# Half of the expert weights split in the prologue, chunk norms and selection reordered, layers 2 and 3 swapped in the tail

## What was changed

Twelve of the 24 matrices are split in the prologue. They are loaded into the part of `acc` that holds no sums yet, ScalarE copies the high parts between its normalisations, VectorE subtracts, and SyncE stores the low parts; VectorE clears that part of `acc` afterwards. The first six batches then split the other twelve, two each where there were four. Chunks 0 and 1 are normalised ahead of the selection, whose one-hots get a tile of their own for each of the four columns; TensorE does the selection behind pair 4 and the transposes of its rows behind pair 8. The scores are split in two portions. In slots without messages layer 2's first half goes ahead of layer 3's.

```diff
-            sels = sb(pa, "sels", [P, 2, STEPS], F32R)
+            sels = sb(pa, "sels", [P, TC, STEPS], F32R)
...
+            HW = 12
+            raw_a = [acc[:, n * KC * D:(n + 1) * KC * D] for n in range(HW)]
+            low_at = [t[:].rearrange("p c e -> p (c e)")[:, n * KC * D:(n + 1) * KC * D] for t in (src_r, dst_r) for n in range(2)]
...
                 load_x(CH - 1)
+                for u in range(HW):
+                    sp.dma_start(raw_a[u].rearrange("p (k h) -> p k h", k=KC),
+                                 (w1, w2, wo)[u % 3][u // 3].rearrange("(k p) h -> p k h", p=P)).then_inc(raw_in_a[u], 16)
+
+                def store_low(u):
+                    sp.wait_ge(low_a, u + 1)
+                    sp.dma_start(wl_ap[u % 3 * NE + u // 3], low_at[u % 4].bitcast(F32)).then_inc(low_out_a[u % 4], 16)
...
+                per = HW // (CH - 1 - XB)
                 for c in range(XB, CH - 1):
                     load_x(c)
+                    for u in range((c - XB) * per, (c - XB + 1) * per):
+                        store_low(u)
                 sp.wait_ge(rows_out, 48)
+                for n in range(4):
+                    sp.wait_ge(low_out_a[n], 16 * (HW // 4))
...
-                A(acc[:], ones[:, 0:1].broadcast_to([P, NB * MW]), ACT.Copy, scale=0.0).then_inc(zeroed, 1)
+                A(acc[:, HW * KC * D:], ones[:, 0:1].broadcast_to([P, NB * MW - HW * KC * D]), ACT.Copy, scale=0.0).then_inc(zeroed, 1)
...
                     if u >= 1:
                         turned(u - 1)
+                    if u >= LC // 2 and u % 2 == 0 and (u - LC // 2) // 2 < HW // 2:
+                        for n in range(2):
+                            w = (u - LC // 2) // 2 * 2 + n
+                            act.wait_ge(raw_in_a[w], 16)
+                            nc.scalar.copy(wh[:, w % 3 * NE + w // 3, :], raw_a[w]).then_inc(high_a, 1)
...
                     if u == LC // 2:
-                        pe.wait_ge(evac, 1)
-                        for c in range(TC):
-                            for h in range(H):
-                                mm = nc.tensor.transpose(bank[c // 2][:, (c % 2 * H + h) * P:(c % 2 * H + h + 1) * P],
-                                                         dclamp[:, h, c * P:(c + 1) * P], ident[:])
-                            mm.then_inc(rowt_done, 1)
+                        selection()
+                    if u == LC:
+                        rows_turned()
...
+                inverse(0)
+                statistics(1)
+                inverse(1)
                 for c in range(TC):
...
-                inverse(0)
-                statistics(1)
+                statistics(2)
+                inverse(2)
...
+                def low_parts(first, last):
+                    for u in range(first, last):
+                        dve.wait_ge(high_a, u + 1)
+                        after(dve, low_out_a[u % 4], 16 * (u // 4))
+                        V.tensor_tensor(low_at[u % 4], raw_a[u], wh[:, u % 3 * NE + u // 3, :].bitcast(F32), ALU.subtract).then_inc(low_a, 1)
...
-                inverse(1)
-                statistics(2)
-                inverse(2)
+                statistics(3)
+                inverse(3)
                 for c in range(0, TC, 2):
                     dve.wait_ge(rowt_done, c + 2)
                     V.tensor_copy(rows_sb[:, c:c + 2, :], bank[c // 2][:].rearrange("p (c e) -> p c e", e=TE)).then_inc(rowt_copied, 1)
-                statistics(3)
-                inverse(3)
-                statistics(CH - 3)
-                inverse(CH - 3)
-                statistics(CH - 2)
-                inverse(CH - 2)
+                low_parts(0, 2)
+                statistics(4)
+                inverse(4)
+                low_parts(2, 6)
+                statistics(5)
+                inverse(5)
                 statistics(CH - 1)
                 inverse(CH - 1)
+                low_parts(6, HW)
+                dve.wait_ge(low_a, HW)
+                link(V.memset(acc[:, 0:HW * KC * D], 0.0))
+                split_q(0, 4)
...
+                split_q(4, CH - 4)
...
-            NW = 3 * NE
+            NW = 3 * NE - HW
             PER = -(-NW // LEAD)
...
+                    if k is None and two:
+                        layer_2(*two, 0)
                     if three_:
                         layer_3(*three_, 0)
-                    if two:
-                        layer_2(*two, 0)
                     if k is not None:
+                        if two:
+                            layer_2(*two, 0)
                         messages(k, 2)
```

More of the change, by code:

```diff
@@ L174, in graph_mixture @@
             dst_l = sb(pa, "dst_l", [P, 1], F32)
-            rows_s = sb(pa, "rows_s", [P, ROW], F32)
-            rows_d = sb(pa, "rows_d", [P, ROW], F32)
-            msg_g = sb(pa, "msg_g", [P, MW], F32)
+            rows_s, rows_d, msg_g = below[:, 0:ROW], over[:, 0:ROW], limit[:, 0:MW]
             prod_g = sb(pa, "prod_g", [P, Q], F32)
@@ L195, in graph_mixture @@
             table_out = [sem(f"table_out{c}") for c in range(CH)]
+            HW = 12
+            raw_in_a = [sem(f"raw_in_a{n}") for n in range(HW)]
+            high_a, low_a, low_out_a = sem("high_a"), sem("low_a"), [sem(f"low_out_a{n}") for n in range(4)]
+            raw_a = [acc[:, n * KC * D:(n + 1) * KC * D] for n in range(HW)]
+            low_at = [t[:].rearrange("p c e -> p (c e)")[:, n * KC * D:(n + 1) * KC * D] for t in (src_r, dst_r) for n in range(2)]
             PAIRS = [(c, i, min(2, CHUNK[c] - i)) for c in range(CH) for i in range(0, CHUNK[c], 2)]
@@ L365, in _, with selection, rows_turned @@
                 nc.tensor.matmul(bank[5][:, TC:2 * TC], ones[:], npair[:], start=True, stop=True).then_inc(pref_done, 1)
-                pe.wait_ge(dprime, 1)
-                for c in range(TC):
[L368 to L372, removed]
+                def selection():
+                    for c in range(TC):
+                        pe.wait_ge(sel_ready, c + 1)
+                        for n, lhs in enumerate((src_r[:, c, 0:P], src_r[:, c, P:TE], dst_r[:, c, 0:P], dst_r[:, c, P:TE],
+                                                 t_fs[:, c:c + 1].broadcast_to([P, P]))):
+                            mm = nc.tensor.matmul(bank[n][:, 0:STEPS], lhs, sels[:, c, :], start=(c == 0), stop=(c == TC - 1))
+                        mm.then_inc(sel_used, 1)
+                def rows_turned():
+                    pe.wait_ge(evac, 1)
+                    for c in range(TC):
+                        for h in range(H):
+                            mm = nc.tensor.transpose(bank[c // 2][:, (c % 2 * H + h) * P:(c % 2 * H + h + 1) * P],
+                                                     dclamp[:, h, c * P:(c + 1) * P], ident[:])
+                        mm.then_inc(rowt_done, 1)
                 def turn(u):
@@ L396, in _ @@
                 pe.wait_ge(bn_var, 1)
+                pe.wait_ge(dprime, 1)
                 for u in range(len(PAIRS) + 1):
@@ L488, in _ @@
                     link(V.tensor_scalar(below[:], iota_s[:], t_en[:, c:c + 1], None, ALU.is_lt))
-                    if c >= 2:
-                        dve.wait_ge(sel_used, c - 1)
-                    V.scalar_tensor_tensor(out=sels[:, c % 2, :], in0=iota_s[:], scalar=t_st[:, c:c + 1], in1=below[:],
+                    V.scalar_tensor_tensor(out=sels[:, c, :], in0=iota_s[:], scalar=t_st[:, c:c + 1], in1=below[:],
                                            op0=ALU.is_ge, op1=ALU.mult).then_inc(sel_ready, 1)
-                inverse(0)
-                statistics(1)
+                statistics(2)
+                inverse(2)
                 dve.wait_ge(sel_used, TC)
@@ L519, in _, with split_q @@
                 last.then_inc(evac, 1)
-                inverse(1)
-                statistics(2)
-                inverse(2)
+                def low_parts(first, last):
[3 more added lines that the diff above has]
+                        V.tensor_tensor(low_at[u % 4], raw_a[u], wh[:, u % 3 * NE + u // 3, :].bitcast(F32), ALU.subtract).then_inc(low_a, 1)
+                def split_q(c, n):
+                    dve.wait_ge(q_copied, 2 * (c + n))
+                    b = slice(c * LC, min((c + n) * LC, NB))
+                    qp = q_parts[:].rearrange("p (b t q) -> p b t q", t=3, q=Q)[:, b]
+                    link(V.tensor_copy(qp[:, :, 0, :], q_keep[:, b]))
+                    link(V.tensor_tensor(q_rest[:, b], q_keep[:, b], qp[:, :, 0, :], ALU.subtract))
+                    link(V.tensor_copy(qp[:, :, 1, :], q_rest[:, b]))
+                    link(V.tensor_tensor(q_keep[:, b], q_rest[:, b], qp[:, :, 1, :], ALU.subtract))
+                    link(V.tensor_copy(qp[:, :, 2, :], q_keep[:, b]))
+                statistics(3)
+                inverse(3)
                 for c in range(0, TC, 2):
@@ L621, in graph_mixture @@
             low = h_lo[:].rearrange("p l u k t -> p (l u k t)").rearrange("p (n w) -> p n w", w=KC * D)
-            NW = 3 * NE
```

(18 more changed lines are left out.)

## What the kernel has to compute

```python
n = _layernorm(x)                                   # 6250 x 256
q = n @ W_dis.T * 0.25                              # 16 scores a node
E = jnp.sum(q[src] * q[dst], axis=-1)
aij, rij = jax.nn.relu(E), jax.nn.relu(-E)
A_sum, R_sum = segment_sum(aij, dst), segment_sum(rij, dst)
XeA_sum = segment_sum(n[src] * aij[:, None], dst)
x = x + (XeA_sum + n * R_sum[:, None]) / (A_sum + R_sum + 0.01)[:, None]

y = _layernorm(x)
w = softmax(y @ Wr + br)                            # 8 experts
h = relu(_bn(einsum('bfd,edh->bfeh', y, W1) + b1, g1, be1, m1, v1))
h = relu(_bn(einsum('bfeh,ehk->bfek', h, W2) + b2, g2, be2, m2, v2))
x = x + einsum('bfed,fe->bfd', einsum('bfeh,ehd->bfed', h, Wo) + bo, w)
```

## The kernel as it stood

| | |
|---|---|
| time, median of 3 | 1539.52 us (1537.66 to 1540.3) |
| profiled execution | 1538.41 us, span 1536.8 us |
| busy: TensorE, VectorE, ScalarE, GpSimd | 1402.0, 1172.6, 1093.6, 881.0 us |
| gathers on GpSimd (880) | 871.2 us, the first at 105.01 us |
| first product of layer 1 | 208.94 us |
| TensorE busy, 210 to 1270 us | 1045.75 of 1060 us |
| TensorE busy, 1270 to 1537 us | 242.40 of 267 us |
| TensorE granted clock, 0 to 20 and 20 to 40 us | 1.00, 0.85 |
| the same, 40 to 120 us, and from 220 us | 0.50, 1.00 |
| VectorE busy, 40 to 60, 60 to 80, 80 to 100 us | 10.63, 4.84, 7.55 us |

### One profiled run, no edit

The page is one execution under the profiler, slowest core; times in us unless marked ns, Lnnn a source line. Parts: engine busy times, 40 slices in busy tenths (PEclk is TensorE's granted clock), DMA queues, the critical chain, the costliest instruction groups (busy, mean ns, idle before and its releaser), DMA issues.

```text
span 1536.8 us, 29521 instructions
## 1 busy us (share of the span) xinstructions
PE 1402.0 (91%) x8986; PEld 1303.3 (85%) x8986; DVE 1172.6 (76%) x3206; ACT 1093.6 (71%) x2233; POOL 881.0 (57%) x917
## 2 busy tenths in 40 slices
PE   3944489999999999999999999999999999899997
PEld 3943368889899999989898999989898999898896
DVE  7424678888888888888888888888888887665654
ACT  5624467778787878778777777777777877666665
POOL 0027667777777777777777777777777770000000
PEclk9555779999999999999999999999999999999999
DMA  4546887767676676777677667767676773444443
GB/s 136 198 143 204 278 262 228 240 198 239 207 230 212 214 239 201 237 220 218 221 218 222 202 220 224 221 213 237 201 233 201 232 227 97 139 133 113 127 124 114
DMA packets 173042, 308.34 MB, mean 201 GB/s; under 512 B 41082, under 2 KB 73654, under 8 KB 172886
## 3 DMA queue, kind: packets, MB, share of 16 engines
q1 hardware_dynamic: 128966, 176.99, 35.8%
q0 software_dynamic: 43920, 129.43, 28.5%
HBM read 285.68 MB, written 20.64 MB: 199 GB/s over the span
## 4 chain that ended last, share of the span: by engine, by line
PE 69%; DVE 9%; ACT 6%; issue 5%; DMA 2%; POOL 1%; SPq 0%; DVEq 0%; ACTq 0%; POOLq 0%
PE bank L790 19%; PE bank L795 10%; PE bank L797 10%; PE bank L796 10%; PE bank L839 6%; PE bank L840 5%; PE bank L841 5%; ACT rows L942 2%; DMA hot_t<-dst_rows 2%; ACT h_f L959 2%; DVE acc L1200 2%; PE bank L859 1%; PE bank L780 1%; DVE acc L1101 1%; POOL rows L764 1%
## 5 line engine op out<-in xcount | busy, mean ns | idle before, releaser
L764 POOL DMA_INDIRECT rows<-xn_table,step x880 | 871.2, 990 | 295.2 <-issue 269.9
L942 ACT ACTIVATE rows<-rows 128x256 f32<-128x256 f32 x880 | 397.9, 500 | 155.9 <-DVE rows L1080 155.9
L790 PE MATMUL bank<-rows,hot 128*128 128x258 f32 x1760 | 470.7, 393 | 10.7 <-issue 10.3
L959 ACT ACTIVATE h_f<-bank,bn_c,bn_s 128x384 f32<-128x384 f32 (+1 forms) x544 | 352.6, 648 | 163.3 <-PE bank L797 160.6
L790 PEld LDWEIGHTS bank<-rows,hot 128*128 128x128 f32 x1760 | 331.7, 195 | 50.2 <-issue 19.3
L839 PE MATMUL bank<-wh,h_hi 128*128 128x256 f32 x784 | 245.2, 313 | 20.5 <-issue 16.1
L1178 DVE TENSOR_TENSOR h_lo<-h_f,h_hi 128x384 fp32r<-128x384 f32 (+1 forms) x272 | 148.0, 545 | 121.7 <-ACT h_hi L968 101.0
L840 PE MATMUL bank<-wh,h_lo 128*128 128x256 f32 x784 | 220.7, 282 | 0.0
L841 PE MATMUL bank<-wl,h_hi 128*128 128x256 f32 x784 | 218.7, 279 | 0.0
L1101 DVE TENSOR_TENSOR acc<-acc,bank 128x258 f32 x440 | 184.3, 419 | 31.4 <-PE bank L790 28.0
L1183 DVE TENSOR_TENSOR h_lo<-h_f,h_hi 128x384 fp32r<-128x384 f32 (+1 forms) x272 | 146.6, 540 | 75.0 <-ACT h_hi L974 74.6
(11 more groups left out here) (170 smaller groups left out, 1911.6 us busy)
## 6 DMA issues: line engine op xcount, KB each, us to landing
wl<-wl_rows SPq DMA_DIRECT2D x408, 256.0 KB, 3.7
hot_t<-dst_rows SPq DMA_DIRECT2D x110, 256.0 KB, 5.0
rows<-xn_table,step POOLq DMA_INDIRECT x880
xn_table<-xnq POOLq DMA_DIRECT2D x6, 1088.0 KB, 5.4
xnq<-in_x SPq DMA_DIRECT2D x6, 1024.0 KB, 6.4
wl_rows<-h_lo SPq DMA_DIRECT2D x24, 256.0 KB, 4.0
xt_f<-xn_table SPq DMA_DIRECT2D x15, 384.0 KB
xg<-in_x SPq DMA_DIRECT2D x15, 384.0 KB
```

The source lines that it names most:

```text
L764: pool.indirect_dma_start(out=rows[:, r, s, :], out_offset=None, in_=table_ap, in_offset=bass.IndirectOffsetOnAxis(ap=step[:, r, s:s + 1], ...
L790: mm = M(prod[s % 2][:, 0:MW], hot[:, s, h, :], rows[:, k % RING, s * H + h, 0:MW], start=(h == 0), stop=(h == H - 1))
L942: A(rows[:, r, s, 0:D], rows[:, r, s, 0:D], ACT.Copy, scale=rows[:, r, s, D:D + 1]).then_inc(msg_ready, 1)
L959: A(h_f[:, m, 0:T], zed[m][:, 0:T], ACT.Relu, bias=bn_c[:, layer, 2 * e + m:2 * e + m + 1], scale=bn_s[:, layer, 2 * e + m:2 * e + m + 1]) ...
```

## Expected

Between the first six batches and the tail it took TensorE as busy 1045.75 of 1060 us. Gains of 11 (batches), 6 (tail) and 2 (prologue) gave 1539.5 - 19 = 1520.5 us, range 1505 to 1534.

## Measured

New time over old: 0.9867, so faster.

The changed kernel takes 1517.81 us (median of 4, 1517.19 to 1518.79) against 1538.59 us for the kernel before in the same comparison: ratio 0.9867, 95% interval 0.985 to 0.9885. The profiled execution has a span of 1515.7 us, 21.1 us less than before.

The account below looks back on a forecast made before the run.

Parts of the forecast that it names:

- The first six batches: First six batches: rounds of 14.2 us become 11 once stores free the broadcast load; five rounds give about 15 us.
- Only 11 of it last: Early message phase: sums beginning 15 us earlier run into the gathers, so 11 us of the batches' gain is counted.
- The prologue 2 us shorter: Prologue: two pairs brought forward win 5 us; late work uses up VectorE's 7.04 us wait and costs some 3.
- The tail 6 us: Tail: TensorE idles 16.1 and 4.0 us there; layer 2's first half put ahead of layer 3 saves 6 us.
- The strongest way to the other side: Prologue: weight copies and late subtractions end it 15 us later, only the tail's 6 us won: about 1548; slower 0.07.
- quicker case: Prologue: TensorE's clock stays at 1.00 longer because fed earlier, ending it some 12 us sooner: about 1508 us.

## Afterwards

### Why the forecast held, and which terms were wrong

The main cause of the outcome is the tail. In slots without messages TensorE paused before layer 3, 20.1 us in all, for the sums of the expert before, which VectorE's queue held behind a subtraction that itself waited for ScalarE. Putting layer 2's first half there cut the time from the last message to the end from 232.8 to 215.2 us. With this change alone the kernel took 1518.26 us against 1539.8 (ratio 0.9857), as much as with the whole change (0.9867). With all of the change but this it took 1537.67 us, ratio 0.9993 with an interval from 0.9977 to 1.0009. That the sums were the wait, and not a pause of TensorE's own as the profile's word "issue" says, was shown by leaving TensorE's order alone and moving only the sums ahead of the subtraction: idle time before layer 3 fell to 3.0 us, the tail to 212.4, the time to 1515.54 us.

The forecast of 1520.5 us lay 2.7 us above the 1517.81 measured. That it came so close is luck: it had counted 11 us for the batches, 6 for the tail and 2 for the prologue, 19 in all, and the traces show 12.0 + 17.7 - 8.5 = 21.2. The tail gave 11.7 us more than forecast and the prologue 10.5 less, and the two errors nearly cancel:

- **The first six batches, 15 us from rounds of 14.2 that would become 11 once the broadcast load no longer waited behind the weight stores: right.** The last sums of batches 0 and 5 lie 69.4 us apart before (13.9 a round) and 53.0 after (10.6), and the load is gone from the first 260 us of the chain that ended last. With what leads from them to the first product of layer 1 the stage became 18.0 us shorter.
- **Only 11 of it last, because the sums meet the gathers: right in mechanism.** From the first gather's start to the last one's end it took 1166.0 us before and 1154.0 after, 12.0 less. GpSimd's waits for its ring fell by 11.5 us, 10.0 of them before 260 us; 5.2 us less of its own "issue" and 4.9 us more of the gathers themselves about cancel. In batches 5 and 12 the sums now follow their gathers by about 20 us, and there the lead of the sums over the kernel before shrinks from 8.2 to 3.5 us; at the last batch it is 3.4. So what the gathers allow in the early batches, not TensorE's earlier start, set when the message phase is done.
- **The prologue 2 us shorter: wrong in sign, 8.5 us longer.** The step that failed is that the late work would fill VectorE's 7 us wait for the last scores and cost 3 us more, against 5 us won by two pairs of blocks brought forward. Those 5 us did not come: the last scores were copied at 94.8 us before and at 96.8 after. And VectorE was held by program order: the last chunk's inverse deviation, not there before 86.8 us, stood ahead of six subtractions, the clearing and the split of the scores, and all of it came behind, so that the engine was done at 108.4 us where it had been at 99.9. With that order alone mended it was done at 98.2, the first gather started 8.4 us earlier, the last message product ended 7.6 us earlier, and the kernel took 1512.17 us. So the gain of the batches was real, and the prologue had spent 8.5 of its 12.0 us.
- **The tail 6 us: the mis-sized term, 17.7.** 20.1 us of idle time stood in the profile; I took 6 of them, without a row that said why the others should stay. 4.7 us stayed, so 15.4 us of the gain are this idle time. The rest is busy time: the same 1424 products from the last message to the end kept TensorE busy for 208.64 us before and 206.28 after. The first product after a pause takes 0.36 us where its neighbours take 0.28, and the granted clock of the last 12.8 us was 0.83 before and 1.00 after; how the 2.4 us divide between the two was not measured.
- **The strongest way to the other side, a prologue 15 us longer with only the tail's gain left, 1548 us**: it came with half its size, and what the batches won paid for it. Nor did the forecast's quicker case come, a prologue 12 us shorter because TensorE's clock stays up longer: the granted clock was 0.63 from 40 to 60 us, where it had been 0.50, and 0.50 from 60 to 120 us as before.

### What to carry to other kernels

Where the profile puts an engine's pause down to "issue", look at what ended on other engines just before it resumed: here sums ended 0.10 us before, and their place in a queue in order was the cause. An instruction whose data are there and for which another engine waits goes ahead of one that still waits itself; that holds for the tail's sums as for the late subtractions of the prologue. A stage that became 18 us shorter is worth only what the next stage can use of it: here the gathers had started 8.5 us later, the sums caught up with them, and 3.4 us were left at the last message.

### What was not expected of the hardware

The prologue's length differs between executions of the same code, and TensorE's granted clock with it. Busy time of the engines, granted clock (PEclk), DMA share and GB/s from 40 to 60 us, in the run with the tail's order alone and in the run with the sums first, whose prologues are the same:

```profile
40.00:60.00 20.00, 19.91 (x98) 19.84 (x98) 11.14 (x57) 13.34 (x31) 2.03 (x2) 0.50 0.60 210
```

```profile
40.00:60.00 20.00, 19.82 (x124) 19.39 (x123) 10.73 (x56) 16.00 (x40) 2.71 (x3) 0.67 0.65 226
```

At 0.50, the lower of the clock's two levels for the whole stretch, TensorE ran 98 products; at 0.67, a part of the stretch at the upper one, 124. From 46 to 52 us it ran 31 products at 0.50 in the one and 54 at 1.00 in the other; from 42 to 46 us it had been busy without a pause in both. The gathers then started at 105.47 and 99.91 us. The Trainium skill, page TensorE: Matmul & The Clock Gate, Part 1, says that the moment of the rise to the upper level varies between runs of one kernel, by about half a microsecond. These two rows differ by more: the one execution has a rise in this stretch, and the other has none.

The times of single executions of these two kernels lie as far apart: with the sums first the profiled execution, at 0.67, took 1513.81 us and two others 1517.27 and 1518.47; with the tail's order alone the profiled one, at 0.50, took 1522.7 us and two others 1514.88 and 1515.14. The others were not traced, so it is not shown that the clock is what parts them.
